# Down product by channel in blocks 0 to 2, and a Gram step with its outer product folded into GpSimd

**Trace summary.** How to read it: one execution, slowest core, us unless ns; L and a number is a source line. 1 busy time by engine, 2 the same in 40 slices (tenths; PEclk the granted TensorE clock), 3 DMA queues, 4 the chain that set the end, 5 groups by cost and what they waited for, 6 DMA issues and landing times.

```text
span 129.0 us, 2450 instructions
## 1 busy us (share of the span) xinstructions
PE 120.4 (93%) x769; PEld 105.0 (81%) x769; DVE 97.4 (76%) x322; ACT 73.2 (57%) x164; POOL 68.0 (53%) x130
## 2 busy tenths in 40 slices
PE   5989996799999999999999999999999999999950
PEld 5858886599988899999888999998889769696730
DVE  3297999966999989678898766776597548878780
ACT  4159996544249978962999636219994040123340
POOL 6266465167886765788875567776641020221230
PEclk9999999999999999999999999999999999999997
DMA  1789769981000000000000000000000000043036
GB/s 48 219 239 327 238 127 323 327 280 51 8 3 0 0 0 0 5 0 3 0 0 0 5 0 0 0 0 5 0 3 0 0 0 0 5 163 131 31 105 220
DMA packets 9725, 9.24 MB, mean 72 GB/s; under 512 B 1690, under 2 KB 9458, under 8 KB 9714
## 3 DMA queue, kind: packets, MB, share of 16 engines
q1 hardware_dynamic: 9170, 8.80, 22.0%
q10 hardware_dynamic: 544, 0.30, 0.8%
HBM read 7.00 MB, written 2.10 MB: 71 GB/s over the span
## 4 chain that ended last, share of the span: by engine, by line
PE 77%; DVE 8%; SPq 3%; DMA 3%; issue 3%; POOL 2%; ACT 1%; POOLq 0%
PE dn L942 35%; PE up L905 16%; PE tp L905 6%; PE up L1010 5%; PE misc L905 3%; DMA wi_raw<-in_L_cond_Wi 3%; PE tp L863 3%; DVE h_lo L604 2%; DVE xr L675 2%; PE dn L927 2%; PE tp L848 1%; PE misc L1037 1%; DVE wo_lo L553 1%; SPq L265 1%; POOL gs_n L336 1%
## 5 line engine op out<-in xcount | busy, mean ns | idle before, releaser
L336 POOL TENSOR_TENSOR gs_n<-gs_row,half_pos 64x1 f32<-64x1 f32 x32 | 24.4, 763 | 25.9 <-DVE gs_row L567 25.4
L942 PE MATMUL dn<-wo_hi,h_hi 128*128 128x256 f32 x128 | 32.7, 285 | 1.0 <-DVE wo_hi L716 1.0
L942 PE MATMUL dn<-wo_lo,h_hi 128*128 128x256 f32 x128 | 33.4, 292 | 0.1
L942 PE MATMUL dn<-wo_hi,h_lo 128*128 128x256 f32 x128 | 32.5, 288 | 0.7 <-DVE h_lo L604 0.7
L942 PEld LDWEIGHTS dn<-wo_hi,h_hi 128*128 128x128 f32 x128 | 22.7, 190 | 1.6 <-ACT h_hi L408 1.2
L942 PEld LDWEIGHTS dn<-wo_lo,h_hi 128*128 128x128 f32 x128 | 22.7, 190 | 1.4 <-issue 1.3
L942 PEld LDWEIGHTS dn<-wo_hi,h_lo 128*128 128x128 f32 x128 | 22.4, 190 | 1.5 <-DVE h_lo L604 0.9
L340 POOL TENSOR_TENSOR gs_f<-gs_ne,neg_two 64x1 f32<-64x1 f32 x31 | 18.5, 598 | 2.6
L345 POOL TENSOR_TENSOR rstd<-ve,half_neg 128x1 f32<-128x1 f32 x16 | 9.3, 583 | 18.2 <-DVE ve L631 17.0
L604 DVE TENSOR_TENSOR h_lo<-up,h_hi 128x512 fp32r<-128x512 f32 x20 | 13.7, 683 | 3.0 <-ACT up L410 2.8
L905 PE MATMUL up<-xT_hi,wi_hi 128*128 128x512 f32 x40 | 15.7, 392 | 0.2 <-ACT wi_hi L444 0.2
(11 more groups left out here) (166 smaller groups left out, 241.7 us busy)
## 6 DMA issues: line engine op xcount, KB each, us to landing
xr<-in_x SPq DMA_DIRECT2D x4, 512.0 KB, 7.6
wo_raw<-in_L_cond_Wo SPq DMA_DIRECT2D x2, 1024.0 KB, 6.0
out<-xr SPq DMA_DIRECT2D x6, 256.0 KB, 2.2
wi_raw<-in_L_cond_Wi SPq DMA_DIRECT2D x4, 256.0 KB, 3.5
wi_raw<-in_L_cond_Wi SPq DMA_DIRECT2D x1, 1024.0 KB, 6.3
gb<-in_L_cond_gamma SPq DMA_DIRECT2D x2, 128.0 KB, 4.6
gb<-in_L_cond_beta SPq DMA_DIRECT2D x2, 128.0 KB, 5.6
out<-xr ACTq DMA_DIRECT2D x1, 256.0 KB, 2.6
```

The lines of the kernel that those rows point to most:

```text
L336: finish(g.tensor_tensor(gs_n[:, i:i + 1], d, half_pos[0:2 * R, :], ALU.pow))
L942: last = nc.tensor.matmul(dn[d % 2][:, 0:H], h[:, k, cut], w[:, b, k, :], start=False, stop=(n == len(order) - 1))
```

**Old kernel.**

- median of 3 runs: 131.57 us (130.93 to 132.93)
- the profiled execution: 130.59 us, its span 129.0 us
- busy: PE, PEld, DVE: 93%, 81%, 76% of the span
- busy: ACT, POOL: 57%, 53%
- the chain that ended last: PE 77%, DVE 8%; down matmuls alone 35%
- granted TensorE clock, mean: 0.994

**Reference program.**

```python
h = gelu(x @ Wi[e] + bi[e])                 # 256 -> 1024
o = h @ Wo[e] + bo[e]                       # 1024 -> 256
r = o + x
hs = (r - mean(r)) / sqrt(var(r) + 1e-12) * gamma[e] + beta[e]
U_o, V_o = gram_schmidt(U), gram_schmidt(V) # 256 x 32 each, column by column
basis = U_o @ V_o.T
strength = sigmoid(relu(mean_tokens(hs) @ w1.T + b1) @ w2.T + b2) * sigmoid(score)
out = hs + strength * ((hs @ basis) @ basis.T[:, :32] @ resp_w.T + resp_b + safety_bias)
```

**Change tried.** In blocks 0 to 2 the down product has Wo as the stationary side (128 output channels) and 512 tokens moving: two halves of 24 matmuls in place of four tiles of 24 with a bias matmul each. ScalarE takes each half out of PSUM, adds the bias and writes oT; after the first up unit of the next block, eight transposes bring it back to rows in the two dn banks, and VectorE's residual sums run in the next up stage. Squares, layer norm and the two setups move accordingly; block 3 keeps the old form. In the Gram step GpSimd makes gs_k from the power, the column and the mask, and VectorE's outer product gs_t is gone. Two more pairs of final tiles (1 and 3) go over ScalarE and GpSimd, and block 2's share of the gate and of the layer norm falls in block 3.

```diff
+CB = NB - 1
-POOL_PAIR = 6
+POOL_PAIRS = (1, 3, 6)
+        HS_AT = 19
+        O_AT = 0
-        ACT_STATS = (NB - 1) * TB
+        ACT_STATS = CB * TB + 2
...
@@ gpsimd
-                finish(g.tensor_scalar(gs_ne[:, i:i + 1], gs_n[:, i:i + 1], GS_EPS, None, ALU.add),
+                finish(g.tensor_tensor(gs_ne[:, i:i + 1], gs_n[:, i:i + 1], gs_eps[0:2 * R, :], ALU.add),
                        norms_in if last else pool_seq)
                 if not last:
-                    finish(g.tensor_tensor(gs_f[:, i:i + 1], gs_ne[:, i:i + 1], neg_two[0:2 * R, :],
-                                           ALU.pow), f_done)
+                    finish(g.tensor_tensor(gs_p[:, i:i + 1], gs_ne[:, i:i + 1], neg_two[0:2 * R, :], ALU.pow))
+                    finish(g.tensor_scalar(gs_k[:, i:i + 1], gs_p[:, i:i + 1], gs[:, i:i + 1],
+                                           mask[:, i:i + 1], ALU.mult, ALU.mult), f_done)
...
@@ scalar
+            def o_evac(blk, k):
+                b = blk // BPS
+                act.wait_ge(half_done, KH * blk + k + 1)
+                if blk >= 1:
+                    act.wait_ge(down_done, blk * TB)
+                nc.scalar.activation(oT[:, k, :], dn[k][:], ACT.Identity,
+                                     bias=boT[:, b * KH + k:b * KH + k + 1]).then_inc(o_out, 1)
+            def scale_final(m):
+                j = POOL_PAIRS[m]
+                b = RESP_ORDER[j][0] // TPS
+                act.wait_ge(fin_pe, j + 1)
+                act.wait_ge(str_done, b + 1)
+                if m >= 2:
+                    act.wait_ge(fin_pool, m - 1)
+                nc.scalar.activation(scaled[:, m % 2, :, :].rearrange("p t h -> p (t h)"), resp_banks[j][:],
+                                     ACT.Copy, scale=strength[:, b:b + 1]).then_inc(fin_act, 1)
...
@@ vector
-            def gs_outer(i):
-                if i + 1 < R:
-                    dve.wait_ge(row_done, i + 1)
-                    v.tensor_scalar(gs_t[:], gs_row[:, i % 2, i + 1:R + i + 1], gs[:, i:i + 1],
-                                    mask[:, i:i + 1], ALU.mult, ALU.mult).then_inc(key_done, 1)
             def gs_eliminate(i):
-                    dve.wait_ge(key_done, i + 1)
-                    v.scalar_tensor_tensor(out=gs[:, cols], in0=gs_t[:],
-                                           scalar=gs_f[:, i:i + 1], in1=gs[:, cols],
+                    dve.wait_ge(row_done, i + 1)
+                    v.scalar_tensor_tensor(out=gs[:, cols], in0=gs_row[:, i % 2, cols],
+                                           scalar=gs_k[:, i:i + 1], in1=gs[:, cols],
...
+                    if blk >= 1 and it < TB:
+                        ln_sum((blk - 1) * TB + it)
...
@@ tensor
+            def down_half(blk, half):
+                b = blk // BPS
+                if blk >= 1:
+                    pe.wait_ge(r_done, (blk - 1) * TB + 2 * half + 2)
+                cut = slice(half * P, (half + 1) * P)
...
+                for n, (k, (h, w)) in enumerate(order):
...
+                    last = nc.tensor.matmul(dn[half][:], w[:, b, k, cut], h[:, k, :],
+                                            start=(n == 0), stop=(n == len(order) - 1))
...
+                last.then_inc(half_done, 1)
+            def o_transposes(blk):
+                pe.wait_ge(o_out, KH * (blk + 1))
+                for t in range(TB):
+                    for k in range(KH):
+                        last = nc.tensor.transpose(dn[t // 2][:, t % 2 * H + k * P:t % 2 * H + (k + 1) * P],
+                                                   oT[:, k, t * P:(t + 1) * P], ident[:])
+                    if t % 2 == 1:
+                        last.then_inc(down_done, 2)
...
@@ beside(t, n), block 3
-                if (t, n) == (1, 3):
+                if (t, n) == (0, 20):
...
+                if (t, n) == (2, 2):
+                    pe.wait_ge(rhs_dve, 1)
+                    gate_hidden(0, False)
+                    gate_hidden(0, True)
+                if (t, n) == (2, 6):
+                    hs_transposes(2)
...
@@ order of the blocks
             for blk in range(NB):
                 for it in range(NI):
                     up_unit(blk * NI + it)
-                for t in range(TB):
...
-                    down_tile(blk * TB + t)
+                    if blk >= 1 and it == O_AT:
+                        o_transposes(blk - 1)
+                if blk < CB:
+                    for half in range(KH):
+                        down_half(blk, half)
+                else:
+                    for t in range(TB):
+                        down_tile(blk * TB + t)
```

More of the change, by code:

```diff
@@ L31 @@
 RESP_ORDER = ((0, 2), (2, 2), (4, 2), (6, 2), (NT - 4, 2), (NT - 8, 2), (NT - 6, 2), (NT - 2, 1), (NT - 1, 1))
-POOL_PAIR = 6
+POOL_PAIRS = (1, 3, 6)
+FIN_DVE = tuple(j for j in range(len(RESP_ORDER)) if j not in POOL_PAIRS)
 SUM_BETA, SUM_REST, SUM_LAST = len(GROUPS) - 1, len(GROUPS), len(GROUPS) + 1
@@ L182, in cond_seq_kernel @@
         down_done = sem("down_done")
+        half_done = sem("half_done")
+        o_out = sem("o_out")
         r_done = sem("r_done")
@@ L357, in _ @@
                     gs_next(blk, "up", it)
-                    if blk >= 1 and it == 0:
-                        inv_std(blk * TB - 1)
                 gs_next(blk, "turn", 0)
-                for t in range(TB):
-                    gs_next(blk, "down", t)
[L363 to L375, removed]
+                if blk >= 1:
+                    inv_std((blk - 1) * TB)
+                    inv_std((blk - 1) * TB + 1)
+                gs_next(blk, "down", 0)
+                if blk >= 1:
+                    inv_std((blk - 1) * TB + 2)
+                    inv_std((blk - 1) * TB + 3)
+                for t in range(1, TB):
+                    gs_next(blk, "down", t)
+            for d in range(CB * TB, NT):
+                if d == NT - 2:
+                    add_final(0)
+                    add_final(1)
+                if d == NT - 1:
+                    pool.wait_ge(th_out, KH * NB + KH)
+                    pool.wait_ge(sum_act, 1)
+                    rest = hs_sum[:, SUM_REST, :]
+                    finish(g.tensor_tensor(rest, hs_sum[:, BPS, :], hs_sum[:, SUM_BETA, :], ALU.add))
+                    finish(g.tensor_tensor(rest, rest, hs_sum[:, BPS + 1, :], ALU.add))
+                    finish(g.tensor_tensor(rest, rest, hs_sum[:, BPS + 2, :], ALU.add), sum_pool)
+                inv_std(d)
+            add_final(2)
         @block.scalar
@@ L499, in _ @@
                     last.then_inc(rows_act, 1)
-                if blk == NB - 1:
-                    proj_hi(0)
-                if blk >= 1:
+                    o_evac(0, 1)
+                elif blk < CB:
+                    squares((blk - 1) * TB)
+                    squares((blk - 1) * TB + 1)
+                    for k in range(KH):
+                        tx_evac(blk + 1, k)
+                    squares((blk - 1) * TB + 2)
+                    squares((blk - 1) * TB + 3)
+                    o_evac(blk, 0)
+                    if blk < BPS:
+                        for c in range(WC):
+                            w1_part(blk * WC + c)
                     th_evac(blk - 1)
[L504 to L507, removed]
+                    o_evac(blk, 1)
+                else:
+                    for t in range(TB):
+                        squares((blk - 1) * TB + t)
                     act.wait_ge(gate_dve, 1)
                     gate_relu(0)
-                    squares(blk * TB + 1)
                     gate_tanh(0)
-                    squares(blk * TB + 2)
+                    squares(CB * TB)
+                    proj_hi(0)
+                    th_evac(blk - 1)
+                    squares(CB * TB + 1)
+                    scale_final(0)
             proj_hi(1)
             th_evac(NB - 1)
+            scale_final(1)
             proj_hi(2)
@@ L608, in ln_sum @@
                 dve.wait_ge(down_done, d + 1)
+                rows = dn[d % 2][:, 0:H]
+                if d < CB * TB:
+                    rows = dn[d % TB // 2][:, d % 2 * H:(d % 2 + 1) * H]
                 if d < ACT_STATS:
-                    v.scalar_tensor_tensor(out=xr[:, d, :], in0=dn[d % 2][:, 0:H], scalar=ones[:],
+                    v.scalar_tensor_tensor(out=xr[:, d, :], in0=rows, scalar=ones[:],
                                            in1=xr[:, d, :], op0=ALU.mult, op1=ALU.add,
@@ L613, in ln_sum @@
                 else:
-                    v.tensor_tensor(xr[:, d, :], dn[d % 2][:, 0:H], xr[:, d, :], ALU.add).then_inc(r_done, 1)
+                    v.tensor_tensor(xr[:, d, :], rows, xr[:, d, :], ALU.add).then_inc(r_done, 1)
             def ln_partial(d):
@@ L646, in ln_gamma, with ln_scale @@
                  .then_inc(y_done, 1)
+            def ln_scale(d):
+                ln_guard(d)
+                ln_gamma(d)
             def ln_beta(d):
@@ L729, in _ @@
                         gs_step(gs_at[blk, "up", it])
[L730 to L735, removed]
```

(166 more changed lines are left out.)

175 lines of the change are left out of this document (52 added, 123 removed).

**After the run.** The kernel now needs 9.9% more time.

The changed kernel takes 144.09 us (median of 4 runs, 143.42 to 144.93) against 131.28 us for the kernel before beside it. The ratio is 1.0995 with a 95% interval of 1.0945 to 1.1044, so it is 9.4 to 10.4% slower. Ratios leave out any run that is over 1.5% above the fastest run of its kernel. Its profiled execution has a span of 142.3 us against 129.0.

A forecast was written before the change was run, and what follows sets the result against it. TensorE was taken to bound the kernel. Savings of 0.6 us steady work and 2.4 us in block 0 make 3.0; with 0.2 us taken off, the forecast was 128.8 us, range 126.6 to 131.6 (8 times in 10).

The forecast's parts named there:

- The gain on TensorE: Down stages of blocks 0 to 2: longer matmuls with less work and filled gaps save 3.0 us together.
- 0.6 us over three blocks: Steady down-stage work: 48 new matmuls take 10.9 us and eight transposes 0.87, against 11.9; about 0.2 us gained per block.
- 2.4 us from filled gaps in block 0: Block 0's down stage: longer matmuls fill TensorE's 1.00 and 0.73 us waits; it ends at 32.2, not 35.45, less 0.87 transposes.
- I take off 0.2 us: Allowance against the gain for one more serial GpSimd operation per Gram step (0.2 to 0.5 us) and layer-norm work in block 3.
- 31 steps fit before the last down stage: Gram chain beside TensorE: condition that all steps, 2.2 us each before the change, finish before block 3's down stage.
- The prediction's own way to the other side: Gram chain grows to 2.8 us a step, ends after the last up stage, algebra holds TensorE 4 us: 132.5 us; no separate chance.
- Work moved to block 3 changes no sum: Gate and transpose work moved from block 2 to block 3 was claimed to leave the total unchanged, 0 us.

**Why the prediction was wrong.**

The forecast was 128.8 us, and the changed kernel takes 144.1.

**The main cause: the chain of 31 Gram steps, which VectorE and GpSimd work off in strict order together with the layer norm.** With all Gram factors left out and nothing else changed, the kernel took 133.5 us in place of 144.1: 10.6 of the 12.8 us that were lost. In the profiles, block 1's down stage then fell from 18.80 to 12.70 us and block 2's from 14.86 to 12.70, and TensorE had no idle time from the first down stage to the last. VectorE's waits for a Gram factor were 6.7 us in the kernel before and 24.8 us in the changed one. What the change did is to put the residual sums and the layer norm of a block into the next block's stages, between Gram steps. There VectorE's last layer-norm row came 15.7 us into the down stage (60.33 less 44.63), but TensorE asked for it at a fixed place, 11.0 us in, and stood 4.71 us. In the kernel before, block 0's last layer-norm row ended at about 42 us and its transposes began at 52.04.

**The gain on TensorE was forecast nearly rightly as a sum.** The step was: 48 matmuls at 0.227 us in place of four tiles, transposes added, 0.6 us over three blocks, and 2.4 us from filled gaps in block 0. With the Gram factors left out, the way from the first down matmul to the last down stage is 74.2 us, against 78.15 in the kernel before. That is 4.0 us less, of which 1.3 is gate work moved on to block 3 (block 2's down stage of before less block 1's, 14.83 less 13.54). This leaves 2.7, against 3.0 forecast. Block 0 with the up stage behind it brings 2.6 of it; blocks 1 and 2, forecast at 0.2 us each, bring about nothing (0.84 us less in the down stage, 0.76 and 0.88 more in the up stage that holds the transposes).

**The step that failed was "I take off 0.2 us" for the Gram chain; it measured 10.6 us.** It is the price of the chain with the layer norm in its new place, not of the one added operation. The prediction asked only whether 31 steps fit before the last down stage, and it counted them at the best step, 2.2 us. The real average was in the same trace: the spreads of the kernel before run from 6.36 to 96.19 us, which is 2.90 a step. The first operand of the small algebra made from it was ready at 99.71 and TensorE came to it at 100.53, so the chain had 0.8 us of slack, less than the 3 us to be won. With the change a step takes 2.54 us at best (2.20 before), 4.29 where two rstd stand in it, and 3.01 on average. The change also wanted the algebra earlier in block 3's stage.

Part of the 10.6 us is not shown to come of the chain. In the profiled executions 1.5 us of the difference lie in the last down stage, where the changed kernel's clock fell behind a stall of 1.59 us; the kernel without Gram factors had the same stall and kept its clock.

**The longer step was the smaller part.** With the old Gram step put back in the changed kernel the time was 141.3 us, which is 2.8 less; its chain still needed 3.0 us a step on average (spreads from 7.4 to 100.4 us). With the new step alone in the kernel before it was 133.9, which is 2.6 more. The rest of the 10.6 us, but for the clock, went only when the factors went, and not with the shorter step: the chain meets the layer norm at its new place. The prediction's own way to the other side (2.8 us a step, 132.5 us) had the right chain, but let it act only once, at the algebra, and not through VectorE's queue in every down stage.

**"Work moved to block 3 changes no sum" was wrong by 4.7 us.** The last down stage grew from 23.57 to 29.54 us with the Gram factors left out. The moved gate work explains 1.3. Four new waits of TensorE (0.21, 1.59, 1.00 and 1.15 us) make 3.95, and 0.7 is unexplained. In the changed kernel the stage was 31.01. The 1.59 us wait came from ScalarE's order: it stood 7.32 us at the gate's relu and 2.01 at its tanh, and the projection, finished on TensorE at 112.1 us, left PSUM at 117.2. With the projection ahead of the gate on ScalarE (and VectorE's strength later) the stage was 27.54 us, and the ratio fell from 1.0995 to 1.0595; about 2.0 us of this is the order, since three other kernels with the stall and a full clock have 29.5 us. Moving VectorE's strength alone left the stage at 29.45 and the stall at 1.52. The stalls of 1.00 and 1.15 us ahead of transposes of hs were not tried; at the second, GpSimd makes a final sum of 1.28 us ahead of the rstd that VectorE waits for.

**The clock added to it.** After the idle stretch of 4.71 us the granted clock of the changed kernel fell to half (1.2 GHz). Its windows:

```profile
60.00:61.00 1.00, 0.62 (x5) 0.62 (x6) 0.93 (x2) 0.00 (x0) 0.90 (x2) 0.94 0.00 0
61.00:62.00 1.00, 1.00 (x6) 1.00 (x5) 0.00 (x0) 0.72 (x3) 0.84 (x2) 0.50 0.00 0
...
63.00:64.00 1.00, 1.00 (x4) 0.80 (x3) 0.15 (x1) 0.33 (x1) 0.84 (x3) 0.50 0.00 0
64.00:65.00 1.00, 1.00 (x6) 0.77 (x5) 0.08 (x1) 0.36 (x1) 0.78 (x2) 0.85 0.00 0
65.00:66.00 1.00, 1.00 (x10) 0.92 (x9) 0.36 (x3) 0.58 (x1) 0.45 (x1) 1.00 0.00 0
```

Added up, this is about 3.4 us at half speed, so an estimated 1.7 us lost. Against the kernel without Gram factors, TensorE's busy time is 1.39 us longer in this down stage (14.09 against 12.70) and 0.45 in the up stage behind it (12.23 against 11.78). The Trainium skill ("TensorE: Matmul & The Clock Gate", What's actually happening) gives the same two levels and ties them to how busy TensorE has lately been; the rows agree with both.

What stays open: how the other 8 us of the 10.6, up to 1.5 of them the slower clock in block 3, divide between the waits on VectorE for a factor and the slower rstd on GpSimd, since both went away together. With the hs transposes moved into the next up stage the two stalls went, and TensorE waited 0.94 us for a piece of Wo and 2.10 us for the Gram algebra instead. The one run of that kernel with a mean clock of 0.994 took 138.5 us, so this later place alone did not bring the gain.

**What to carry to other kernels.**

Before shortening the bound engine's stages, find the serial chains (steps that each need the last one's result) that run beside it and compare the time at which their result is ready with the time at which it is wanted; the chain's average pace counts, waits on in-order queues included, and not its best step. When a change delays some work by a stage, look at what now stands ahead of it in each in-order queue and at the fixed place where the bound engine asks for it. Small waits of one engine for another (a gate, a scalar) belong behind all work that is ready.

**What the runs showed of the hardware that was not expected.**

- Short stalls of TensorE cost clock in some executions and not in others. In the changed kernel TensorE stood 1.59 us, from 117.2 to 118.7 us, and the granted clock was 0.73 from 118 to 120 and 0.50 from 120 to 122. With the same stall (1.52 to 1.59 us) three other kernels kept 1.00. A stall of 1.94 us in block 2 was followed by 0.50 for 3 us in the kernel with VectorE's gate strength later, and by 1.00 with ScalarE's gate moved as well. The stalls of 3.42 to 4.71 us in block 1, one in each of four kernels, were all followed by 0.50.
- Pairs of weight load and fp32r matmul with 512 moving columns run 0.227 us apart (12 in 2.72 us) and with 256 columns 0.119 (24 in 2.86 us), at the 2.4 GHz level. So two of the short ones cost 0.012 us more than one long one: the wider form saves 5%. The Trainium skill ("TensorE: Matmul & The Clock Gate", Back-to-back issue gap) gives 131 ns for 512 columns in a sustained stream of weight load and matmul pairs; the rows here show 227 for fp32r, and the measurement decides.
